# A layernorm, attention and feed-forward layer on eight cores: smaller weight pieces in another order, other passes over the first two token groups, and a reordered start

## The chip, the cores and the metric

The kernel runs as one program on the eight cores of one Trainium2 chip. Each core computes two of the sixteen sequences, with no exchange between cores. The time is device microseconds of the slowest core. Times of single instructions come from one profiled execution; the profile is that of its slowest core, core 6, unless a core is named.

## The reference

```python
xn = layernorm(x, eps=1e-5)                      # x: 16 x 2048 x 1024, float32
# attention, one head of 128, causal
Q, K, V = xn @ Wq, xn @ Wk, xn @ Wv              # 1024 x 128 each
attn = softmax(causal(Q @ K.T * 128 ** -0.5)) @ V @ Wo
# feed-forward, 1024 -> 4096 -> 1024
hidden = xn @ W1 + b1
phase = cos(theta) * w_real + sin(theta) * w_imag
q = hidden + phase * (w_imag * sin(theta + hidden * 0.1)) * 0.1
out = x + attn + relu(q) @ W2 + b2
```

## The kernel before, in words

**Tiling.** A core has 4096 tokens, in 16 groups of 256 (`GT`), each of two tiles of 128. The 4096 features of the feed-forward are 32 chunks of 128. A **unit** (g, c) is one group and one chunk: `f1` (line 497) multiplies the chunk's columns of W1 by the group's normalized tokens `xn`, 8 products into a bank of `psW` (line 506); ScalarE takes the sine of it into `ss` (line 514); VectorE makes `u` from sine and bank (line 519), which frees the bank; then `relu` (line 526) writes `rb`, one of 12 buffers, on ScalarE (line 532) for some early units and on VectorE (line 536) for all others. Units alternate between two psW banks, so unit u waits for the `u` of unit u - 2. A **turn** of `f2` multiplies `rb` by the chunk's rows of W2, 4 products into the four banks `psO` (line 587).

**Passes.** From group 2 on, units run group by group, and the 32 turns of a group add up in psO. Groups 0 and 1 share the loading of the weights: units of both groups take turns (group 0 is `HEAD` = 5 units ahead), and since psO holds one group at a time, their turns are cut into passes over ranges of chunks (`passes`, line 472). At the end of a pass VectorE adds psO to the residual tile X (`evict`, line 545); the last one or three turns of a pass run merged, bank by bank, behind all of their waits.

**Order.** The order is written out by one loop over slots: slot s issues unit s, then what is planned for that slot (attention, layernorm, transposes), then turns until the next turn is less than `lag` slots behind (`usual_lag`, line 661). Each engine runs its queue in this order, and waits on semaphores.

**Weights.** W1 and W2 are loaded once per core, float32 cast to bfloat16 in the DMA, in pieces of the chunk counts in `PIECES`, each piece with its own semaphore (`l_w1_p`, `l_w2_p`). All are issued from POOL (lines 196 and 203) on one queue, in the order of the calls at the end of `build_nc`; Wqkv and Wo stand between them. In bfloat16 one chunk of either weight is 256 KB.

**Start.** TensorE first multiplies a tile of ones (`idle_work`, line 216), 140 products and later some fills of 8 or 10. The first four token tiles are normalized on VectorE (line 298), transposed on TensorE (line 309) and copied to `xn` on ScalarE (line 321) or VectorE (line 322); group 1 needs the copies of tiles 2 and 3, both on ScalarE.

Of the kernel before, what the change touches and what calls it, by code (L numbers as in the profile page):

```python
# [29 lines left out]
LAG = 5  # L30
# [1 line left out]
XBAR = 4  # L32
WARM = 140
RELU_ACT = 16
HEAD = 5
NWIDE = 6
PIECES = (1, 1, 1, 1, 1, 1, 2, 2, 2, 2, 2, 4, 4, 4, 4)
NPIECE = len(PIECES)
FIRST = [sum(PIECES[:p]) for p in range(NPIECE)]
PIECE_OF = [p for p in range(NPIECE) for _ in range(PIECES[p])]  # L40
MAGIC = 1.5 * 2.0 ** 23
# [50 lines left out]
def build_nc():  # L92
# [17 lines left out]
    with ExitStack() as ctx:  # L110
# [6 lines left out]
        def sem(name):  # L117
            return ctx.enter_context(nc.semaphore(name))
# [39 lines left out]
        act = Queue(sem("s_act"))  # L158
# [19 lines left out]
        def load_x(tile, buf, *free):  # L178
            sp.after(*free)
            t_x[tile] = l_x[buf].start(sp, lambda e: e.dma_start(  # L180
                X[buf][:], x_in[tile * 128:(tile + 1) * 128, :]))
# [9 lines left out]
        def load_w1(p):  # L191
            cols = NCD * PIECES[p] * 128
            src = w1[FIRST[p] * 128 * D:FIRST[p] * 128 * D + 128 * cols].rearrange(
                "(p c) -> p c", p=128)
            dst = W1_sb[:, FIRST[p] * D:FIRST[p] * D + cols]
            t_w1[p] = l_w1[p].start(pool, lambda e: e.dma_start(dst, src))

        def load_w2(p):
            cols = PIECES[p] * D
            src = w2[FIRST[p] * 128 * D:FIRST[p] * 128 * D + 128 * cols].rearrange(  # L200
                "(p c) -> p c", p=128)
            dst = W2_sb[:, FIRST[p] * D:FIRST[p] * D + cols]
            t_w2[p] = l_w2[p].start(pool, lambda e: e.dma_start(dst, src))

        def w1_block(c, k):
            p = PIECE_OF[c]
            at = FIRST[p] * D + (k * PIECES[p] + c - FIRST[p]) * 128
            return W1_sb[:, at:at + 128]
# [5 lines left out]
        def idle_work(n):  # L214
            for _ in range(n):
                pe.do(lambda e: e.matmul(psO[3][:, 0:128], diag[:], diag[:], start=True,
                                         stop=True, skip_group_check=True))
# [48 lines left out]
        def take_bank():  # L266

            b = bank_no[0] % 2
            bank_no[0] += 1
            return b, bank_free[b]  # L270
# [31 lines left out]
        def ln_transpose(tile, tm, tm_key, t_norm, copier):  # L302

            g, tt = divmod(tile, 2)
            b, free = take_bank()
            ps = psA[b][:].bitcast(BF16)
            pe.after(t_norm, t_idn, free)
            for k in range(NCD):
                fn = lambda e, k=k: e.transpose(
                    ps[:, k * 128:(k + 1) * 128], tm[:, k * 128:(k + 1) * 128],  # L310
                    idn_sb[:])
                if k < NCD - 1:
                    pe.do(fn)
            t = pe.mark(fn)
            t_tm_free[tm_key] = t
            copier.after(t, f1_done[g - 3] if g >= 3 else None)
            dst = xn[xn_buf[g]][:].rearrange("p (k n) -> p k n", k=NCD)[
                :, :, tt * 128:(tt + 1) * 128]
            src = ps.rearrange("p (k n) -> p k n", k=NCD)
            t_xn[g, tt] = bank_free[b] = copier.mark(  # L320
                (lambda e: e.copy(dst, src)) if copier is act else
                (lambda e: e.tensor_copy(dst, src)))
# [130 lines left out]
        def weighted(J):  # L453
# [4 lines left out]
            for c in range(qi + 1):  # L458
# [4 lines left out]
                if c < qi:  # L463
# [5 lines left out]

        passes = [(0, 0, 5), (1, 0, 5), (0, 5, 10), (1, 5, 10), (0, 10, 17),
                  (1, 10, 17), (0, 17, 25), (1, 17, 25), (0, 25, 32), (1, 25, 32)]
        passes += [(g, 0, NCF) for g in range(2, NG)]

        units = [(0, c) for c in range(HEAD)]
        for c in range(NCF):
            units.append((1, c))
            if c + HEAD < NCF:
                units.append((0, c + HEAD))  # L480
        units += [(g, c) for g in range(2, NG) for c in range(NCF)]
# [10 lines left out]
        t_sin, t_stt, t_relu = {}, {}, {}  # L492
# [28 lines left out]
                bank[:, 0:GT], ALU.mult, ALU.add))  # L521

        def on_act(u):
            return 0 <= u < RELU_ACT and u % 2 == 0

        def relu(u):
            c = units[u][1]
            i, free = rb_free.pop(0)
            rb_of[u] = rb[i]
            if on_act(u):  # L530
                act.after(t_stt[u], free)
                t_relu[u] = act.mark(lambda e: e.activation(
                    rb_of[u][:], u2[u % 2][:], AF.Relu, bias=b1c[:, c:c + 1]))
            else:
                dve.after(t_stt[u], free)
                t_relu[u] = dve.mark(lambda e: e.tensor_scalar(  # L536
                    rb_of[u][:], u2[u % 2][:], b1c[:, c:c + 1], 0.0,
                    ALU.add, ALU.max))
            rb_ix[u] = i
# [73 lines left out]
        def at(slot, fn):  # L613
            plan.setdefault(slot, []).append(fn)
# [44 lines left out]
            at(base + tb, lambda: trans(b))  # L659

        def usual_lag(slot):
            return max(LAG, min(10, 10 - (slot - 36) // 5))

        lag = {}

        def plan_tile(J, l0, e0, t0, p0):
            for si in range(n_seg(J)):
                at(l0 + si, lambda si=si: logits(J, si))
                at(t0 + 2 * (si // 2), lambda si=si: probs_t(J, si))
            at(e0, lambda: expo(J))  # L670
            at(p0, lambda: weighted(J))

            for slot, less in ((2, 2), (3, 2), (4, 1), (5, 1)):
                lag[e0 + slot] = usual_lag(e0 + slot) - less
# [34 lines left out]
        def add_b2(g, tt, *ready):  # L709
# [7 lines left out]
        tms = [(xn_tm[:], "tm"), (pr[:, 0:D], "p0"), (pr[:, D:2 * D], "p1"),  # L717
               (lg[:, 1024:1536].bitcast(BF16), "lg")]
        sts, norms = {}, {}
# [3 lines left out]
        def stats(tile):  # L723
            sts[tile] = ln_stats(tile, tile)
# [16 lines left out]
        ln_transpose(1, *tms[1], norms[1], dve)  # L741
        idle_work(10)
        stats(2)
        load_w2(0)
        stats(3)
        norm(2)
        norm(3)

        for p in (7, -1, -2, -3, -4, 8, 9):
            load_w1(p) if p > 0 else load_w2(-p)  # L750
        t_wqkv = l_wqkv.start(pool, lambda e: e.dma_start(Wqkv_sb[:], wqkv))
        for p in (-5, -6, 10, -7, 11):
            load_w1(p) if p > 0 else load_w2(-p)
        t_wo = l_wo.start(pool, lambda e: e.dma_start(Wo_sb[:], wo))
        for p in (-8, -9, -10, 12, -11, 13, -12, 14, -13, -14):
            load_w1(p) if p > 0 else load_w2(-p)

        for slot in range(1, HEAD):
            at(slot, lambda: idle_work(8))
        at(2, lambda: ln_transpose(2, *tms[2], norms[2], act))  # L760
        at(3, lambda: ln_transpose(3, *tms[3], norms[3], act))
        at(13, lambda: load_x(4, 4, t_stt[10]))


        def first_attention():
# [23 lines left out]
        for slot in range(64):  # L789
            lag.setdefault(slot, usual_lag(slot))  # L790
# [103 lines left out]
```

## Time and profile before

| | us |
|---|---|
| median of 3 runs | 1030.14 |
| lowest | 1028.88 |
| the profiled execution | 1030.41 |
| its span on the slowest core, core 6 | 1028.9 |
| spans of the eight cores | 1025.3 to 1028.9 |
| TensorE busy on core 6 | 994.8 (97%) |
| VectorE busy | 601.8 (58%) |
| ScalarE busy | 396.3 (39%) |

The span is counted from a core's first instruction to its last; the execution's time has 1.5 us more around it. In the profile, W1_sb and W2_sb both read `W_sb`, since numbers are left out of names; line 506 is always W1 and line 587 always W2. A row of the timeline merges equal instructions that follow each other, and names the idle time before them and what ended it. A few records of matmuls are missing, so a row can show 11 products where the program has 12.

### The profile page before, as it was taken

What the parts mean: (1) busy time and instruction counts of PE and PEld (TensorE: products, weight loads), DVE (VectorE), ACT (ScalarE), POOL (GpSimd) and SP (SyncE); (2) the same over time, 40 slices, a digit from 0 to 9 for tenths busy, and PEclk for the clock granted to TensorE, in tenths of its full rate; (3) what the DMA queues carried; (4) which work ended last, traced back from release to release, by engine and by line L of the source; (5) the groups of instructions that cost most, each with busy time, mean ns of one, the idle gap of its engine ahead of it and who ended that gap; (6) DMA issues with size and microseconds to landing.
All of it is one profiled execution on the core that took longest, in us unless ns stands there. A gap on an engine that the chain in (4) does not pass through costs nothing.

```text
span 1028.9 us, 20971 instructions; the slowest of 8 cores (1025.3 to 1028.9 us)
## 1 busy us (share of the span) xinstructions
PE 994.8 (97%) x7254; PEld 687.5 (67%) x7379; DVE 601.8 (58%) x1511; ACT 396.3 (39%) x742; POOL 75.7 (7%) x132
## 2 busy tenths in 40 slices
PE   8887999999999999999999999999999999999998
PEld 7554656666676666767666676766667666676765
DVE  5565466655666656665555556565565665655544
ACT  3343532343424344353343334234442434435221
POOL 6200010000100000010000101000010100000000
PEclk9998999999999999999999999999999999999999
DMA  9999744333435335264323425232344433514321
GB/s 184 181 175 179 129 82 125 79 65 76 111 86 106 79 89 100 63 133 92 89 41 107 83 68 120 80 82 62 76 111 86 112 77 85 101 42 102 91 54 42
DMA packets 85912, 98.85 MB, mean 96 GB/s; under 512 B 61616, under 2 KB 61744, under 8 KB 84784
## 3 DMA queue, kind: packets, MB, share of 16 engines
q1 hardware_dynamic: 76448, 62.87, 23.8%
q0 software_dynamic: 9216, 34.61, 20.2%
q8 instruction: 60, 0.98, 0.4%
q14 instruction: 44, 0.36, 0.1%
q10 hardware_dynamic: 144, 0.03, 0.0%
HBM read 84.02 MB, written 16.78 MB: 98 GB/s over the span
## 4 chain that ended last, share of the span: by engine, by line
PE 86%; DMA 4%; DVE 3%; issue 3%; ACT 2%; POOL 1%; another core or an unknown queue 1%; DVEq 0%; ACTq 0%; SPq 0%; POOLq 0%
PE psW L506 40%; PE psO L587 38%; DMA W_sb<-w 3%; PE psA L342 3%; PE psA L459 1%; PE psO L566 1%; PE psA L362 1%; PE psA L390 1%; DVE X L545 1%; DVE u L519 1%; ACT pr L414 1%; ACT ss L514 1%; ACT L412 1%; DMA X<-x 0%
## 5 line engine op out<-in xcount | busy, mean ns | idle before, releaser
L506 PE MATMUL psW<-xn,W_sb 128*128 128x256 bf16 x4064 | 519.0, 273 | 5.9 <-DVE u L519 4.4
L587 PE MATMUL psO<-W_sb,rb 128*128 128x512 bf16 x1938 | 488.6, 380 | 20.1 <-DMA W_sb<-w 11.5
L506 PEld LDWEIGHTS psW<-xn,W_sb 128*128 128x128 bf16 x4064 | 395.2, 98 | 135.9 <-issue 8.3
L514 ACT ACTIVATE ss<-psW,ph_sb 128x256 bf16<-128x256 f32 x508 | 237.9, 474 | 582.1 <-PE psW L506 361.8
L519 DVE SCALAR_TENSOR_TENSOR u<-ss,Rp_sb,psW 128x256 f32<-128x256 bf16 x508 | 243.5, 480 | 309.9 <-ACT ss L514 308.7
L587 PEld LDWEIGHTS psO<-W_sb,rb 128*128 128x128 bf16 x2048 | 198.9, 98 | 185.1 <-issue 19.7
L536 DVE TENSOR_SCALAR rb<-u,fp_sb 128x256 bf16<-128x256 f32 x504 | 177.0, 351 | 47.8 <-DVE u L519 22.6
L545 DVE TENSOR_TENSOR X<-psO,X 128x512 f32<-128x512 f32 x96 | 60.2, 683 | 11.6 <-PE psO L587 11.6
L712 POOL DMA_DIRECT2D X<-b2rep x32 | 30.0, 939 | 304.2 <-DMA X<-x 295.2
L288 POOL TENSOR_SCALAR rs<-mv 128x1 f32<-128x1 f32 x32 | 8.5, 267 | 591.8 <-DVE mv L286 549.2
L401 DVE TENSOR_SCALAR_CACHE_REDUCE lg<-psA 128x512 f32<-128x512 f32 (+2 forms) x80 | 48.3, 604 | 0.0
L412 ACT ACT_TABLE_LOAD x32 | 41.1, 1283 | 0.6
L417 ACT ACT_TABLE_LOAD x32 | 41.1, 1283 | 0.6
L414 ACT ACTIVATE pr<-lg,mx 128x128 bf16<-128x128 f32 (+15 forms) x32 | 38.5, 1202 | 0.4
L342 PE MATMUL psA<-xn,Wqkv_sb 128*128 128x256 bf16 x256 | 30.6, 273 | 0.0
L342 PEld LDWEIGHTS psA<-xn,Wqkv_sb 128*128 128x128 bf16 x256 | 25.1, 98 | 2.9
L298 DVE TENSOR_SCALAR xn_tm<-X,mv,rs 128x1024 bf16<-128x1024 f32 x29 | 23.5, 812 | 1.2 <-POOL rs L291 1.2
L419 DVE RECIPROCAL sm<-sm 128x1 f32<-128x1 f32 x32 | 5.2, 163 | 32.5 <-ACT pr L414 32.4
L283 DVE BATCH_NORM_STATS2 bn<-X 128x6 f32<-128x512 f32 x32 | 22.0, 687 | 1.8 <-DMA X<-x 1.8
L390 PE MATMUL psA<-K_fm,Q_fm 128*128 128x512 bf16 (+3 forms) x66 | 22.5, 340 | 0.1
L284 DVE BATCH_NORM_STATS2 bn<-X 128x6 f32<-128x512 f32 x32 | 21.6, 676 | 0.0
L459 PE MATMUL psA<-pT,V_tm 128*128 128x128 bf16 x272 | 20.4, 219 | 0.3 <-DVE u L519 0.3
(60 smaller groups left out, 264.2 us busy)
## 6 DMA issues: line engine op xcount, KB each, us to landing
X<-x SPq DMA_DIRECT2D x60, 512.0 KB, 5.3
X<-b2rep POOLq DMA_DIRECT2D x32, 512.0 KB, 5.4
out<-X SPq DMA_DIRECT2D x64, 256.0 KB, 3.2
W_sb<-w POOLq DMA_DIRECT2D x8, 1024.0 KB, 74.3
W_sb<-w POOLq DMA_DIRECT2D x10, 512.0 KB, 30.4
W_sb<-w POOLq DMA_DIRECT2D x12, 256.0 KB, 11.3
Wqkv_sb<-wqkv POOLq DMA_DIRECT2D x1, 768.0 KB, 25.5
pT<-pr SPq DMA_TRANSPOSE x26, 3.5
```

The source lines that it names most:

```text
L342: fn = lambda e, k=k, col=col, w=w: e.matmul(psA[b][:, col:col + GT], w[:, k * DK:(k + 1) * DK], xg[:, k * GT:(k + 1) * GT], start=(k == 0 ...
L390: fn = lambda e: e.matmul(psA[b][:, 0:w], Q_fm[:, half * 128:(half + 1) * 128], K_fm[:, si * 512:si * 512 + w], start=True, stop=not last, ...
L401: t = dve.mark(lambda e: e.tensor_scalar(lg[:, si * 512:si * 512 + w], psA[b][:, 0:w], 1.0, None, ALU.mult, ALU.max, accum_out=mx[:, si:si ...
L412: act.do(lambda e: e.preload_act_table_set("exp_and_others"))
L414: state["exp"] = t_exp[J] = act.mark(lambda e: e.activation(pr[:, 0:n], lg[:, 0:n], AF.Exp, bias=mx[:, 4:5], accum_out=sm[J % 2][:, 0:1]))
L417: act.do(lambda e: e.preload_act_table_set("trig_and_small"))
L506: fn = lambda e, k=k: e.matmul(bank[:, 0:GT], w1_block(c, k), xg[:, k * GT:(k + 1) * GT], start=(k == 0), stop=(k == NCD - 1), skip_group_ ...
L514: t_sin[u] = act.mark(lambda e: e.activation(sines, bank[:, 0:GT], AF.Sin, scale=0.1, bias=ph_sb[:, c:c + 1]))
L519: t_stt[u] = dve.mark(lambda e: e.scalar_tensor_tensor(u2[u % 2][:], sines, Rp_sb[:, c:c + 1], bank[:, 0:GT], ALU.mult, ALU.add))
L536: t_relu[u] = dve.mark(lambda e: e.tensor_scalar(rb_of[u][:], u2[u % 2][:], b1c[:, c:c + 1], 0.0, ALU.add, ALU.max))
L545: partial[g, i] = bank_out[i] = dve.mark(lambda e: e.tensor_tensor(xt[:, h * 512:(h + 1) * 512], psO[i][:], xt[:, h * 512:(h + 1) * 512], ...
L587: fn = lambda e, i=i, tt=tt, h=h, u=u, c=c: e.matmul(psO[i][:], rb_of[u][:, tt * 128:(tt + 1) * 128], W2_sb[:, c * D + h * 512:c * D + (h ...
```

## The change

Pieces of W1 and W2 have one chunk (the first six) or two (thirteen more); before, eight of the thirty had four. The order in which POOL issues them is new. Group 0 runs 3 units ahead instead of 5, the passes of groups 0 and 1 have 6, 6, 6, 7 and 7 chunks instead of 5, 5, 7, 8 and 7, and `lag` is 9 up to slot 61 and 5 from there on, instead of falling from 10 to 5 in steps. The relus of units 0 and 2 move from ScalarE to VectorE. The transposes of tiles 2 and 3 both stand in slot 2, each followed by 16 fill products, and slots 0 and 1 have 8 each. The load of token tile 4 is issued in slot 16, behind the `u` of unit 14, instead of slot 13, behind that of unit 10.

```diff
-HEAD = 5
+HEAD = 3
 NWIDE = 6
-PIECES = (1, 1, 1, 1, 1, 1, 2, 2, 2, 2, 2, 4, 4, 4, 4)
+PIECES = (1,) * 6 + (2,) * 13
...
-        passes = [(0, 0, 5), (1, 0, 5), (0, 5, 10), (1, 5, 10), (0, 10, 17),
-                  (1, 10, 17), (0, 17, 25), (1, 17, 25), (0, 25, 32), (1, 25, 32)]
+        passes = [(g, a, b) for a, b in ((0, 6), (6, 12), (12, 18), (18, 25), (25, 32))
+                  for g in range(2)]
...
         def on_act(u):
-            return 0 <= u < RELU_ACT and u % 2 == 0
+            return 4 <= u < RELU_ACT and u % 2 == 0
...
         def usual_lag(slot):
-            return max(LAG, min(10, 10 - (slot - 36) // 5))
+            return 9 if slot < 62 else LAG
...
         stats(2)
-        load_w2(0)
         stats(3)
...
-        for p in (7, -1, -2, -3, -4, 8, 9):
-            load_w1(p) if p > 0 else load_w2(-p)
+        def load_all(*pieces):
+            for which, p in pieces:
+                (load_w1 if which == 1 else load_w2)(p)
+
+        load_all((2, 0), (2, 1), (2, 2), (2, 3), (2, 4), (2, 5), (1, 7), (1, 8))
         t_wqkv = l_wqkv.start(pool, lambda e: e.dma_start(Wqkv_sb[:], wqkv))
-        for p in (-5, -6, 10, -7, 11):
-            load_w1(p) if p > 0 else load_w2(-p)
+        load_all((2, 6), (1, 9), (2, 7), (2, 8), (1, 10))
         t_wo = l_wo.start(pool, lambda e: e.dma_start(Wo_sb[:], wo))
-        for p in (-8, -9, -10, 12, -11, 13, -12, 14, -13, -14):
-            load_w1(p) if p > 0 else load_w2(-p)
-
-        for slot in range(1, HEAD):
-            at(slot, lambda: idle_work(8))
-        at(2, lambda: ln_transpose(2, *tms[2], norms[2], act))
-        at(3, lambda: ln_transpose(3, *tms[3], norms[3], act))
-        at(13, lambda: load_x(4, 4, t_stt[10]))
+        load_all((1, 11), (2, 9), (1, 12), (2, 10), (2, 11), (1, 13), (1, 14), (2, 12),
+                 (1, 15), (2, 13), (2, 14), (2, 15), (1, 16), (1, 17), (1, 18), (2, 16),
+                 (2, 17), (2, 18))
+
+        at(0, lambda: idle_work(8))
+        at(1, lambda: idle_work(8))
+        for tile in (2, 3):
+            at(2, lambda tile=tile: ln_transpose(tile, *tms[tile], norms[tile], act))
+            at(2, lambda: idle_work(16))
+        at(16, lambda: load_x(4, 4, t_stt[14]))
```

Three places in the order of instructions. First POOL's issues of weight pieces from the load of Wo on, before:

```order
L754 DMA Wo_sb<-wo 128x1024
L203 DMA W_sb<-w 128x2048 x3
L196 DMA W_sb<-w 128x4096
L203 DMA W_sb<-w 128x4096
L196 DMA W_sb<-w 128x4096
L203 DMA W_sb<-w 128x4096
L196 DMA W_sb<-w 128x4096
L203 DMA W_sb<-w 128x4096 x2
```

and after the change (line 196 is W1, line 203 is W2; 1024 columns are one chunk):

```order
L755 DMA Wo_sb<-wo 128x1024
L196 DMA W_sb<-w 128x2048
L203 DMA W_sb<-w 128x2048
L196 DMA W_sb<-w 128x2048
L203 DMA W_sb<-w 128x2048 x2
L196 DMA W_sb<-w 128x2048 x2
L203 DMA W_sb<-w 128x2048
L196 DMA W_sb<-w 128x2048
L203 DMA W_sb<-w 128x2048 x3
L196 DMA W_sb<-w 128x2048 x3
L203 DMA W_sb<-w 128x2048 x3
```

No piece of four chunks is left, and the two weights alternate in steps of one to three pieces of two chunks.

The second place is TensorE at its start, from the first W1 product to the first of group 1 (which waits for `s_act`, the copies on ScalarE), before without its last rows:

```order
L506 MATMUL psW<-xn,W_sb 128x256 [waits l_w1_1]
L506 MATMUL psW<-xn,W_sb 128x256 x7
L216 MATMUL psO<-diag 128x128 x8
L506 MATMUL psO<-xn,W_sb 128x256 [waits l_w1_2]
L506 MATMUL psO<-xn,W_sb 128x256 x7
L216 MATMUL psO<-diag 128x128 x8
L309 MATMUL psA<-idn_sb,pr 128x128 [waits s_dve]
L309 MATMUL psA<-idn_sb,pr 128x128 x7
L506 MATMUL psO<-xn,W_sb 128x256 [waits l_w1_3]
```

and after:

```order
L506 MATMUL psO<-xn,W_sb 128x256 [waits l_w1_2]
L506 MATMUL psO<-xn,W_sb 128x256 x7
L309 MATMUL psA<-idn_sb,pr 128x128 [waits s_dve]
L309 MATMUL psA<-idn_sb,pr 128x128 x7
L216 MATMUL psO<-diag 128x128 x16
L309 MATMUL psA<-idn_sb,lg 128x128 [waits s_dve]
L309 MATMUL psA<-idn_sb,lg 128x128 x7
L216 MATMUL psO<-diag 128x128 x16
L506 MATMUL psO<-xn,W_sb 128x256 [waits s_act]
L506 MATMUL psO<-xn,W_sb 128x256 x7
L506 MATMUL psO<-xn,W_sb 128x256 [waits l_w1_3]
```

The first product of group 1 stands behind three units of group 0 instead of five, and the units of chunks 3 and 4 come behind it.

The third place is TensorE at the end of the fifth pass (group 0, the third range of chunks), before:

```order
L506 MATMUL psW<-xn,W_sb 128x256 [waits s_dve]
L506 MATMUL psW<-xn,W_sb 128x256 x7
L587 MATMUL psO<-W_sb,rb 128x512 [waits l_w2_10,l_w2_11]
L587 MATMUL psO<-W_sb,rb 128x512 x11
L506 MATMUL psW<-xn,W_sb 128x256 [waits s_dve]
L506 MATMUL psW<-xn,W_sb 128x256 x7
```

and after:

```order
L587 MATMUL psO<-W_sb,rb 128x512 [waits l_w2_10]
L587 MATMUL psO<-W_sb,rb 128x512 x3
L506 MATMUL psW<-xn,W_sb 128x256 [waits s_dve]
L506 MATMUL psW<-xn,W_sb 128x256 x7
L587 MATMUL psO<-W_sb,rb 128x512 [waits l_w2_11]
L587 MATMUL psO<-W_sb,rb 128x512 x11
```

Before, piece 11 of W2 holds chunks 16 to 19 and the merged turns are 14 to 16; now it holds chunks 16 and 17 and the merged turns are 15 to 17.

## Rows read from the trace of the kernel before

**Rows 1.** Windows: span; PE, PEld, DVE, ACT, POOL busy us; PEclk; DMA share; GB/s.

```profile
94.00:100.00 6.00, 5.71 (x17) 2.45 (x18) 2.77 (x5) 0.00 (x0) 0.00 (x0) 0.51 1.04 203
178.00:1028.90 850.90, 841.00 (x6018) 579.15 (x6124) 498.56 (x1262) 329.25 (x610) 46.35 (x76) 1.00 0.37 85
```

**Rows 2.** Timeline of PE, 0 to 185 us: start, length, line, instruction, [idle before].

```profile
14.47 2.17 PE L506 MATMUL psW<-xn,W_sb 128*128 128x256 bf16 x16 [0.61 <-DMA W_sb<-w]
...
18.43 0.61 PE L309 MATMUL psA<-idn_sb,pr 128*128 128x128 bf16 x8
...
23.59 1.03 PE L506 MATMUL psO<-xn,W_sb 128*128 128x256 bf16 x8 [1.46 <-ACT xn L321]
...
30.91 1.04 PE L506 MATMUL psW<-xn,W_sb 128*128 128x256 bf16 x8
...
32.65 1.04 PE L506 MATMUL psW<-xn,W_sb 128*128 128x256 bf16 x8
36.17 2.75 PE L587 MATMUL psO<-W_sb,rb 128*128 128x512 bf16 x12 [2.48 <-DMA W_sb<-w]
...
60.96 2.75 PE L587 MATMUL psO<-W_sb,rb 128*128 128x512 bf16 x11 [3.16 <-DMA W_sb<-w]
...
94.29 4.90 PE L587 MATMUL psO<-W_sb,rb 128*128 128x512 bf16 x11 [5.91 <-DMA W_sb<-w]
98.99 1.48 PE L506 MATMUL psW<-xn,W_sb 128*128 128x256 bf16 x8
...
177.94 1.04 PE L506 MATMUL psW<-xn,W_sb 128*128 128x256 bf16 x8
```

**Rows 3.** Waits of PE, 14 to 178 us: total us, times, longest.

```profile
PE psO L587 <- DMA W_sb<-w: 11.5, 3, 5.9
PE psW L506 <- DVE u L519: 3.9, 8, 1.1
PE psO L587 <- DVE X L545: 1.6, 5, 0.7
PE psO L506 <- ACT xn L321: 1.5, 1, 1.5
PE psO L587 <- DVE rb L536: 1.3, 2, 0.7
```

**Rows 4.** DMA issues near 25.2, 26.8, 27.9, 28.4, 31.6, 31.5 us; last: us to landing.

```profile
W_sb<-w POOLq DMA_DIRECT2D x1, 512.0 KB, 35.9
W_sb<-w POOLq DMA_DIRECT2D x1, 512.0 KB, 46.9
W_sb<-w POOLq DMA_DIRECT2D x1, 512.0 KB, 53.2
W_sb<-w POOLq DMA_DIRECT2D x1, 1024.0 KB, 58.6
W_sb<-w POOLq DMA_DIRECT2D x1, 1024.0 KB, 93.5
X<-x SPq DMA_DIRECT2D x1, 512.0 KB, 10.1
```

**Rows 5.** Timeline of ACT, 19.9 to 21 us.

```profile
20.00 0.51 ACT L532 ACTIVATE rb<-u,fp_sb 128x256 bf16<-128x256 f32 x1 [2.78 <-DVE u L519]
...
20.77 1.00 ACT L321 COPY xn<-psA 128x1024 bf16<-128x1024 bf16 x1
```

**Rows 6.** The page's groups: busy us, mean ns of one; idle before, its releaser.

```profile
L536 DVE TENSOR_SCALAR rb<-u,fp_sb 128x256 bf16<-128x256 f32 x504 | 177.0, 351 | 47.8 <-DVE u L519 22.6
```

**Rows 7.** Cores: span, mean granted clock.

```profile
core 3: 1027.3 us, clock 0.994
...
core 6: 1028.9 us, clock 0.996
```

**Rows 8.** Waits of PE on core 3, 14 to 178 us.

```profile
PE psO L587 <- DMA W_sb<-w: 7.5, 3, 4.9
```

## What the change will do to the time

> **What bounds the kernel now.** I read the profile in this order: the windows, the waits of TensorE, TensorE's timeline, the DMA issues, and last the cores. The windows [rows 1] show that from 178 us on TensorE is busy 841.0 of 850.9 us, and that part has the same instructions in the same order after the change. So the whole question is the head, from the first W1 product at 14.47 us to the start of unit 70 at 177.94 us [rows 2].
>
> That head lasts 163.5 us. I count its TensorE work from the program before and price it with the timeline: a W1 unit of 8 products and a W2 turn of 4, each of 2048 columns, take 1.74 us together (30.91 to 32.65 [rows 2]), and 8 fill products or transposes of 128 columns, at the same cost per column, about 0.45. 135 units and turns at 0.87 are 117.5 us, and Q, K, V, the attention products, the shares of Wo, the transposes and 32 fill products make 20.8. Together 138.3 us. The other 25.2 us are not work, and the waits [rows 3] say what they are: 11.5 us for W2 pieces (three waits), 3.9 for `u` on VectorE (which frees psW), 1.6 for evictions, 1.3 for relus on VectorE, 1.5 for a copy of xn1 on ScalarE. After the longest weight wait, 5.9 us, the clock is granted at 0.51 from 94 to 100 us [rows 1], between its levels of 2.4 and 1.2 GHz: the W2 products at 94.29 take 4.90 us for 11 records, where the 12 at 36.17 take 2.75, and the unit behind takes 1.48 instead of 1.04 [rows 2]. That is 2.6 us more. 2.8 us stay without a name.
>
> The weight waits are a matter of order. The stream of pieces is full (DMA share 1.04 [rows 1]), but at 94.29 us TensorE waits for one chunk, number 16, that opens a four-chunk piece, and ahead of that piece the queue has landed 1024 KB of W1 (issued near 28.4, landed 58.6 later, at 87.0 [rows 4]) whose first user is the unit at 98.99 [rows 2].
>
> **The change part by part.** The landing of each piece I take from the bytes ahead of it in the queue, since these add up to the same total before and after. The anchors: 3840 KB at 36.17 us, 7424 KB at 60.96, 12288 KB at 94.29 (the ends of the three waits [rows 2]; 25.2 + 35.9 = 61.1 says the same of the second [rows 4]), and all 17408 KB at 31.6 + 93.5 = 125.1 [rows 4]. Between the anchors that is 145, 146 and 166 KB per us. The need of a piece is 14.47 us plus the work ahead of it in the new order plus the waits so far.
>
> *Start.* The first token copy of xn1 begins at 20.77 us although its transposes begin at 18.43 and end near 18.9, because a relu stands ahead of it in ScalarE's queue, which waited 2.8 us for VectorE and began at 20.00 [rows 2, 5]. Now the first four relus are on VectorE, and ScalarE does the two copies behind three sines. TensorE reaches the first xn1 product after 3 units, 4 fills of 8, and 2 tile transposes, near 20.7; the second copy ends near 20.9 (transposes near 19.4 to 19.8, copy 1.0). The wait of 1.5 us shrinks to about 0.25: 1.2 us gained. VectorE does two relus more (0.35 us each [rows 6]) while TensorE is in units that do not need them; if that cover is gone they cost 0.7. The 16 additional fill products cost 0.9.
>
> *First pass.* It now ends with chunk 5. The merged turns of chunks 3 to 5 stand behind 13 units, 3 turns, 48 fills and 16 transposes, 17.6 us of work, so they are asked for near 32.6. 3584 KB land at 36.17 - 256/145 = 34.4. The wait is 1.8 us, where 2.5 stood [rows 2].
>
> *Third pass end, chunks 9 to 11.* 7424 KB again, so 61.0. Asked for after 25 units, 15 turns and the rest, 41.4 us of work: 55.9, plus 0.25, plus 1.8, plus some 0.9 of waits for VectorE: 58.9. The wait is 2.1 us, where 3.2 stood.
>
> *Fifth pass end, chunks 15 to 17.* The piece with 16 and 17 now ends at 10752 KB, which land at 61.0 + 3328/146 = 83.8. Asked for after 37 units and 27 turns, 66.6 us of work: 81.1 plus about 6 of waits is 87. No wait, and no fall of the clock: 5.9 + 2.6 gone. All later pieces land 5 us or more ahead of their need by the same sums; the last lands at 125 and is asked for near 143.
>
> So 11.5 + 2.6 becomes 3.9: 10.2 gained.
>
> *Lag.* It is 9 up to slot 61, where it fell from 10 to 5. The two waits for relus (1.3 us), late in the head at lag 6 and 5, should go: 1.3 gained. The sudden step to 5 at slot 62 puts five turns behind each other on TensorE; evictions at pass ends cost 1.6 now, and I let that stand. The waits for `u` (3.9) I leave as they are: bounds are 0, since lag 9 puts more W2 turns between units, and about double, since a denser TensorE leaves VectorE less slack.
>
> *POOL and SP.* Eight more DMA issues on POOL hold nothing: its next work is the layernorm of tile 4 at slot 21. On SP the load of tile 4 moves behind the scale-add of unit 14, near 40.4 us; it landed 10.1 us after issue [rows 4], so near 50.5, and VectorE asks for it behind unit 21, near 52.9. Nothing, at worst some 2 us.
>
> Sum for core 6: 1.2 - 0.9 + 10.2 + 1.3 = 11.8 us, and its execution of 1030.4 us (span 1028.9 [rows 7], 1.5 us around it) would take 1018.6. But the slowest core sets the time, and core 6 had the most weight waits. Core 3 has 7.5 instead of 11.5 [rows 3, 8] and a span of 1027.3 [rows 7]: it gains 4.0 less, 7.8, and comes to 1019.5, 1021.0 with the 1.5. Between 1018.6 and 1021.0 I forecast **1020 us**. The median before, 1030.14, is 0.3 below the profiled execution.
>
> **The rivals.**
>
> *The waits for weights are replaced by waits for VectorE.* The weight waits gave VectorE time to catch up. If waits for `u` and evictions double (5.5 us more), or tile 4 comes 2 us late in VectorE's queue, the gain shrinks to 2 to 6 us: 1024 to 1028. Against it: `u` holds TensorE up for 3.9 us of 163.5 [rows 3], and its relus of 0.35 us [rows 6] are short beside the 1.74 us of a unit and a turn.
>
> *The waits for VectorE go too.* With lag 9 and the relus untangled, up to 5.5 + 2.8 more: 1012 to 1016.
>
> *A full stream cannot be helped.* If every wait is only moved to the next piece, 14.1 us stay and the rest brings 1.6: 1028.8. The Trainium skill's "Perfetto Trace Analysis", section "DMA Optimizations", says that splitting DMAs helps if the DMA engines are generally idle; here they are at a share of 1.04. By that rule the forecast is 1028.8, by the rows 1020, because the rows show 1024 KB landed 12 us before use ahead of a piece that was late. The same holds if the head's gain is given back behind it, for which I see no place: the load and the accumulate of b2 have some 6 us to spare.
>
> *Slower than before: the smaller pieces slow the stream.* Two 512 KB pieces landed between 26.8 + 46.9 = 73.7 and 27.9 + 53.2 = 81.1, 138 KB per us; the six of 1024 KB between 87.0 and 125.1, 161 [rows 4]. At 138 from 61 us on, the pieces land at 85.1 (chunk 17) and 133.3 (last), still ahead of 87 and 143: no loss. It costs from about 120 KB per us on, and makes the kernel slower than 1030 below 106, where the last piece lands at 155 us. No row is near that. The Trainium skill's "DMA: Bandwidth & Descriptors" advises 1 MiB or more per DMA (section "Bandwidth") and fits a fixed 2.0 us to each ("Anatomy of one DMA"). By an estimate from that page the eight additional DMAs would bring the last piece 16 us later, to 141: the margin is used up but no time is lost. The rows speak for much less than 2.0 us in series.
>
> **How the numbers follow.** Forecast, 1016 to 1024: 0.64. VectorE in the place of the weights, 1024 to 1028: 0.13. Its waits gone too, below 1016: 0.12. Full stream or gain given back, 1028 to 1031: 0.07. Slow stream, above 1030: 0.04. The range 1013 to 1028 holds the first, the second and most of the third, 0.85; VectorE's bounds (0 and double) lie within it. A change of 2%, 20.6 us, is about what a measurement of this kernel can tell from none. Faster by that would need nearly all of the 25.2 us that are not work: 0.02. Slower by that would need a stream far under 100 KB per us: 0.02. Within 2%: 0.96.
>
> **What will show it.** In TensorE's waits, W2 pieces should hold two waits near 34 and 61 us of about 2 us each, and none near 85 to 95; the granted clock there should stay at 1.00. The wait for the ScalarE copy should be under 0.5 us. Unit 70 should start near 166 us on core 6. If waits for `u` are above 8 us, the first rival holds; if weight waits follow each other behind 61 us, the stream is slower than its bytes say, or order was not the cause. If unit 70 starts near 166 us and the time stays at 1030, something behind the head takes the gain.

## The result, and the profile after

| | before | after |
|---|---|---|
| median, us | 1030.52 | 1017.78 |
| lowest, us | 1028.88 | 1017.11 |
| ratio after to before, with its 95% interval | | 0.9882 [0.9863, 0.9902] |
| the profiled execution, us | 1030.41 | 1018.68 |
| spans of the eight cores, us | 1025.3 to 1028.9 | 1014.2 to 1016.9 |
| TensorE busy on the slowest core | 97% | 98% |

The change gains 12.2 us (1.2%, interval 1.0 to 1.4%): 1017.78, where 1020 was forecast with a range of 1013 to 1028. The four runs after lie between 1017.11 and 1018.68. The medians, here and below, take in every run, and where one of them was slow (one of the four before, at 1065.78 us) they lie too high, so gains are read from the ratios, which use fast runs alone. The slowest core of the profiled execution is now core 3; core 6 is shown as well, since the prediction's sums are its.

The windows of core 6 after: span, busy time of PE, PEld, DVE, ACT and POOL, granted clock, DMA share, GB/s.

```profile
88.00:94.00 6.00, 6.00 (x44) 4.13 (x43) 4.89 (x14) 2.21 (x5) 0.00 (x0) 1.00 1.06 208
94.00:100.00 6.00, 6.00 (x57) 4.39 (x55) 1.58 (x6) 4.45 (x9) 0.00 (x0) 1.00 1.00 168
100.00:166.00 66.00, 62.88 (x458) 41.65 (x457) 44.01 (x108) 25.71 (x52) 5.30 (x8) 1.00 0.70 139
166.00:1014.00 848.00, 844.59 (x6112) 577.71 (x6109) 497.17 (x1260) 328.40 (x608) 45.53 (x76) 1.00 0.39 85
```

From 94 to 100 us TensorE is busy all the time at a clock of 1.00, where before it was granted 0.51 [rows 1]. TensorE's timeline on core 6 says when the same work is reached: start, length, line, instruction, count, and in brackets the idle time ahead and what ended it.

```profile
15.27 1.03 PE L506 MATMUL psW<-xn,W_sb 128*128 128x256 bf16 x8 [0.39 <-DVE xn L322]
...
22.55 2.78 PE L506 MATMUL psO<-xn,W_sb 128*128 128x256 bf16 x24 [0.35 <-ACT xn L321]
...
35.59 2.75 PE L587 MATMUL psO<-W_sb,rb 128*128 128x512 bf16 x12 [0.91 <-DMA W_sb<-w]
...
61.12 2.75 PE L587 MATMUL psO<-W_sb,rb 128*128 128x512 bf16 x12 [0.72 <-DMA W_sb<-w]
...
88.46 2.75 PE L587 MATMUL psO<-W_sb,rb 128*128 128x512 bf16 x12
...
106.46 1.03 PE L506 MATMUL psW<-xn,W_sb 128*128 128x256 bf16 x8 [1.19 <-DVE u L519]
...
163.81 1.04 PE L506 MATMUL psW<-xn,W_sb 128*128 128x256 bf16 x8
```

The three W2 waits of [rows 2], 2.48, 3.16 and 5.91 us, are now 0.91, 0.72 and none; the third set of twelve products takes 2.75 us instead of 4.90. The last row is unit 70: 163.81 instead of 177.94, 14.1 us earlier, and the span of core 6 is 14.0 us shorter (1028.9 to 1014.9). From unit 70 to the end it is 851.1 us, and was 851.0. So all of the gain lies in the head, and nothing of it is given back behind it.

TensorE's waits on core 6, 14 to 166 us (total us, times, longest), against [rows 3]:

```profile
PE psW L506 <- DVE u L519: 3.2, 6, 1.2
PE psO L587 <- DMA W_sb<-w: 1.6, 2, 0.9
PE psO L587 <- DVE X L545: 1.1, 5, 0.2
PE psW L506 <- DVE xn L322: 0.4, 1, 0.4
PE psO L506 <- ACT xn L321: 0.4, 1, 0.4
PE psW L506 <- DMA W_sb<-w: 0.3, 1, 0.3
PE psA L309 <- DVE rb L536: 0.3, 1, 0.3
PE psA L309 <- DVE lg L298: 0.2, 1, 0.2
```

W2 has gone from 11.5 to 1.6 us, and the relu wait ahead of W2 products (L587, 1.3) is gone. What is left longest is `u`, 3.2 instead of 3.9. On core 3, the slowest, W2 costs even less (0.8), and one wait of another kind stands out, that for the first token tile; it had 7.5 us of W2 waits before [rows 8]:

```profile
PE psW L506 <- DVE u L519: 3.8, 7, 1.2
PE psA L309 <- DVE xn_tm L298: 3.1, 1, 3.1
PE psO L587 <- DVE X L545: 1.1, 5, 0.2
PE psO L587 <- DMA W_sb<-w: 0.8, 2, 0.5
```

That 3.1 us is a late start: core 3's first W1 product is at 17.80 us, those of the other cores at 15.22 to 16.13 (before: 14.47 to 16.56 over the eight). Its unit 70 starts at 165.59 us, 1.4 to 2.8 us later than on the others, and its span is 1.3 to 2.7 us longer than theirs. So the late start fits its being the slowest core of this execution.

The page's group of W2 products before (core 6), and its two costliest groups and its weight queue after (packets, MB, share of 16 engines):

```profile
L587 PE MATMUL psO<-W_sb,rb 128*128 128x512 bf16 x1938 | 488.6, 380 | 20.1 <-DMA W_sb<-w 11.5
...
L506 PE MATMUL psW<-xn,W_sb 128*128 128x256 bf16 x4064 | 519.2, 273 | 4.5 <-DVE u L519 4.3
L587 PE MATMUL psO<-W_sb,rb 128*128 128x512 bf16 x2048 | 505.5, 379 | 2.0 <-DVE X L545 1.1
...
q0 software_dynamic: 10368, 34.61, 20.8%
```

The W2 products are not faster (379 ns, before 380); the gain is in the last column, 2.0 us of idle time ahead of them on core 3, where core 6 had 20.1 before. The queue moves the same 34.61 MB in as large a share of time (20.2% before).

### The profile page after: what moved, and what is told of

Its sections match the earlier page's. It is cut to its first block, busy times and chain, and to the rows that moved or that the text cites. A ratio compares the mean times of both kernels' runs of the same rounds, so it can differ in the third digit from the quotient of the medians.

```text
span 1016.9 us, 21145 instructions; the slowest of 8 cores (1014.2 to 1016.9 us)
## 1 busy us (share of the span) xinstructions
PE 1000.6 (98%) x7395; PEld 689.4 (68%) x7395; DVE 602.2 (59%) x1513; ACT 395.7 (39%) x740; POOL 79.2 (8%) x140
## 3 DMA queue, kind: packets, MB, share of 16 engines
q0 software_dynamic: 10368, 34.61, 20.8%
HBM read 84.02 MB, written 16.78 MB: 99 GB/s over the span
## 4 chain that ended last, share of the span: by engine, by line
PE 92%; DVE 3%; DMA 2%; issue 2%; ACT 1%; POOL 1%; DVEq 0%; SPq 0%; ACTq 0%; POOLq 0%
PE psW L506 41%; PE psO L587 41%; PE psA L342 3%; PE psA L459 1%; PE psA L390 1%; PE psA L362 1%; PE psO L566 1%; DMA W_sb<-w 1%; DVE X L545 1%; DMA X<-x 1%; DVE bn L283 0%; DVE bn L284 0%; DVE u L519 0%; POOL W_sb L203 0%; ACT ss L514 0%
## 5 line engine op out<-in xcount | busy, mean ns | idle before, releaser
L587 PE MATMUL psO<-W_sb,rb 128*128 128x512 bf16 x2048 | 505.5, 379 | 2.0 <-DVE X L545 1.1
L587 PEld LDWEIGHTS psO<-W_sb,rb 128*128 128x128 bf16 x2048 | 198.7, 98 | 170.6 <-issue 4.9
L390 PE MATMUL psA<-K_fm,Q_fm 128*128 128x512 bf16 (+2 forms) x80 | 27.8, 347 | 0.0
```

Of the source, the lines that this page charges most:

```text
L390: fn = lambda e: e.matmul(psA[b][:, 0:w], Q_fm[:, half * 128:(half + 1) * 128], K_fm[:, si * 512:si * 512 + w], start=True, stop=not last, ...
L587: fn = lambda e, i=i, tt=tt, h=h, u=u, c=c: e.matmul(psO[i][:], rb_of[u][:, tt * 128:(tt + 1) * 128], W2_sb[:, c * D + h * 512:c * D + (h ...
```

## The experiments

**Theory:** TensorE waited because the order of bytes in the full weight queue did not fit the order in which the program asks for them; order, passes and lead bring the two together. **Rivals:** it is the size of the pieces; it is what goes easier on VectorE (lag, relus); it is the start. Each experiment is the kernel after, or before, with one thing or one group of things changed. They ran in four groups on different chips, whose times of the kernel before were 1030.6 to 1031.9; so I compare ratios to it (0.001 is 1.03 us; the kernel after has 0.9882), and microseconds only within a group.

| kernel | median, us | ratio to before | 95% interval |
|---|---|---|---|
| late pieces as before | 1025.74 | 0.9954 | 0.9937 to 0.9972 |
| late bytes as before, pieces of two | 1021.84 | 0.9912 | 0.9895 to 0.9929 |
| order of use, pieces as before | 1017.63 | 0.9874 | 0.9857 to 0.9891 |
| before with pieces of two | 1023.69 | 0.9924 | 0.9900 to 0.9948 |
| gradual lag | 1020.70 | 0.9904 | 0.9889 to 0.9920 |
| first relus on ScalarE | 1018.00 | 0.9873 | 0.9852 to 0.9895 |
| no fill products | 1018.27 | 0.9880 | 0.9862 to 0.9897 |
| tile 4 early | 1018.00 | 0.9880 | 0.9864 to 0.9895 |
| before with pieces of two and lag 9 | 1025.55 | 0.9932 | 0.9918 to 0.9946 |
| more relus on ScalarE | 1019.00 | 0.9878 | 0.9864 to 0.9892 |
| weights ahead of the angles | 1019.99 | 0.9885 | 0.9871 to 0.9899 |
| lead of 5 with all else in the head | 1026.02 | 0.9941 | 0.9928 to 0.9955 |

### Order or size: three versions of the late pieces

The first puts pieces of four and the order of before back from chunk 16 on:

```diff
-PIECES = (1,) * 6 + (2,) * 13
+PIECES = (1, 1, 1, 1, 1, 1, 2, 2, 2, 2, 2, 4, 4, 4, 4)
...
+        load_all((1, 11), (2, 9), (2, 10), (1, 12), (2, 11), (1, 13), (2, 12),
+                 (1, 14), (2, 13), (2, 14))
```

> The changed kernel, but from chunk 16 on the pieces have four chunks and stand in the order of before (W1 20 to 23 ahead of W2 16 to 19). Theory (order and size of the late pieces decide): the turns of chunks 15 to 17, asked for near 88 us, wait for W2 16 to 19, which is 12288 KB into the queue and lands near 94: one wait of 5 to 7 us there and a granted clock near half behind it, so 5 to 9 us more than the changed kernel: 1023 to 1027. Rival (the equal passes and the lead of 3 units did it): no such wait, 1017 to 1019.

Measured: 1025.74 (0.9954), 7.4 us slower than the kernel after by the ratios. TensorE's W2 waits on its slowest core, core 3, in the timeline:

```profile
35.03 2.75 PE L587 MATMUL psO<-W_sb,rb 128*128 128x512 bf16 x12 [0.54 <-DMA W_sb<-w]
60.36 2.75 PE L587 MATMUL psO<-W_sb,rb 128*128 128x512 bf16 x12 [0.70 <-DMA W_sb<-w]
94.84 5.28 PE L587 MATMUL psO<-W_sb,rb 128*128 128x512 bf16 x12 [6.96 <-DMA W_sb<-w]
```

and the windows of the same core:

```profile
88.00:94.00 6.00, 0.00 (x0) 0.00 (x0) 1.89 (x6) 0.93 (x3) 0.00 (x0) 0.66 1.08 211
94.00:100.00 6.00, 5.16 (x13) 1.84 (x14) 2.08 (x3) 0.00 (x0) 0.00 (x0) 0.50 0.98 165
```

The third wait of before is back, with its fall of the clock: 0.50 is the lower level of 1.2 GHz, against 2.4 GHz at 1.00, and TensorE had stood still from 88 to 94 us. The wait and the slow products (5.28 instead of 2.75) make 9.5 us, of which 7.4 show in the time.

The second keeps before's order of bytes but cuts each four into two twos:

```diff
...
+        load_all((1, 11), (1, 12), (2, 9), (2, 10), (1, 13), (1, 14), (2, 11), (2, 12),
+                 (1, 15), (1, 16))
+        load_all((2, 13), (2, 14), (1, 17), (1, 18), (2, 15), (2, 16), (2, 17), (2, 18))
```

> The changed kernel with its pieces of two, but from chunk 16 on in the byte order of before. W2 16 and 17 end at 11776 KB and land near 91, asked for near 88. Theory: a wait of 2 to 4 us there and no fall of the clock, 1019.5 to 1022, about half way between the changed kernel and the one with four-chunk pieces. Rival (size alone matters, not order): no wait, 1017 to 1019. Rival (order alone matters): the same time as with four-chunk pieces, 1023 to 1027.

Measured: 1021.84, half way, as expected (0.9912, between 0.9874 of the next kernel and 0.9954): W2 chunks 16 and 17 no longer wait for the rest of their piece, but still for W1 that is used later. Core 6:

```profile
91.69 5.28 PE L587 MATMUL psO<-W_sb,rb 128*128 128x512 bf16 x12 [2.93 <-DMA W_sb<-w]
```

The wait is as long as expected; that the clock falls behind it (5.28 us for twelve products) was not expected.

The third keeps the pieces of four and only sorts them by first use:

```diff
-PIECES = (1,) * 6 + (2,) * 13
+PIECES = (1, 1, 1, 1, 1, 1, 2, 2, 2, 2, 2, 4, 4, 4, 4)
...
+        load_all((1, 11), (2, 9), (2, 10), (2, 11), (1, 12), (2, 12), (1, 13), (2, 13),
+                 (1, 14), (2, 14))
```

> The changed kernel with pieces of four chunks from chunk 16 on, in the order of first use. W2 16 to 19 then ends at 11264 KB and lands near 87 to 88, just as it is asked for. Theory (what stands ahead of a piece decides): 0 to 1 us of waits there, 1017 to 1019. Rival (pieces of two are needed): 3 us of waits or more, 1020.5 or above. If the smaller pieces slow the stream, the last piece lands earlier here than with pieces of two: near 125 instead of 127 us.

Measured: 1017.63 (0.9874), the same as the kernel after, and 8.1 us faster than the first of the three, which has the same pieces and differs in their order alone. On its slowest core, core 7:

```profile
35.83 2.75 PE L587 MATMUL psO<-W_sb,rb 128*128 128x512 bf16 x12 [0.58 <-DMA W_sb<-w]
61.92 2.75 PE L587 MATMUL psO<-W_sb,rb 128*128 128x512 bf16 x12 [1.41 <-DMA W_sb<-w]
95.55 1.03 PE L506 MATMUL psW<-xn,W_sb 128*128 128x256 bf16 x8 [0.81 <-DMA W_sb<-w]
```

So the order does it; the size is not needed, and the rival of size falls. Cutting pieces is worth some 4 us where the order is bad (0.9954 to 0.9912) and nothing where it is good (0.9874 and 0.9882). The Trainium skill's "Perfetto Trace Analysis", section "DMA Optimizations", names splitting for DMA engines that are generally idle. Here they were at a share of 0.98 to 1.08 in the windows of the first of these kernels, and splitting under the old order still paid. Order paid twice as much.

### Before with the new pieces alone

```diff
-PIECES = (1, 1, 1, 1, 1, 1, 2, 2, 2, 2, 2, 4, 4, 4, 4)
+PIECES = (1,) * 6 + (2,) * 13
...
+        load_all((2, 0), (2, 1), (1, 7), (2, 2), (2, 3), (2, 4), (1, 8), (1, 9))
...
+        load_all((2, 5), (2, 6), (2, 7), (1, 10), (2, 8))
...
+        load_all((1, 11), (2, 9), (1, 12), (2, 10), (2, 11), (1, 13), (1, 14), (2, 12),
+                 (1, 15), (2, 13), (2, 14), (2, 15), (1, 16), (2, 16), (1, 17), (1, 18),
+                 (2, 17), (2, 18))
```

Lead, passes, lag and start stay as before; the pieces stand in that program's own order of use, but for two that stand a little early.

> The kernel before with pieces of two and the order of first use of its own passes; passes, lead, lag and start stay as they were. Theory: of its three W2 waits the first (2.5 us) stays, the second (3.2) falls to at most 1.5, the third (5.9) and the half clock behind it (2.6) go: 8 to 10 us gained, 1020 to 1022. Rival (the passes are needed to bring use and landing together): less than 5 us gained, 1025 or above.

Measured: 1023.69 (0.9924), some 7.8 us faster than before, and slower than the expected 1020 to 1022. The waits near 61 and 94 us are gone, but the first one is not, and on core 3 the clock falls behind it:

```profile
39.08 4.43 PE L587 MATMUL psO<-W_sb,rb 128*128 128x512 bf16 x12 [3.70 <-DMA W_sb<-w]
```

New pieces in the order of use are thus some 60% of the gain on this program (0.0076 of 0.0118). What makes the rest was tried from both ends.

### The lag

In the kernel after, a lag that falls in steps:

```diff
-            return 9 if slot < 62 else LAG
+            return max(LAG, min(10, 10 - (slot - 42) // 5))
```

> The changed kernel with a lag of 10 up to slot 46, from there falling by one every five slots to 5, in the manner of before. Theory (the lag of 9 up to slot 61 took away the two waits for relus late in the head, 1.1 to 1.3 us): they come back, 0.5 to 1.5 us slower than the changed kernel, 1018.3 to 1019.3. Rival (the lag brings nothing): 1017.3 to 1018.3 and no wait for a relu above 0.3 us.

Measured: 1020.70 (0.9904), by the ratios 2.3 us above the kernel after and 2.5 to 3.2 above three other kernels of its group that differ little from that one (0.9873 to 0.9880, in the next part): more than expected. Core 6's waits:

```profile
PE psW L506 <- DVE u L519: 5.0, 8, 1.6
PE psO L587 <- DVE X L545: 2.2, 7, 0.9
PE psO L587 <- DVE rb L536: 0.9, 1, 0.9
```

Not only a relu wait comes back: `u` grows from 3.2 to 5.0 and evictions from 1.1 to 2.2. These three are 3.8 us more, while the W2 waits on this core go (1.6 us after).

The lag of 9 up to slot 61 put into the kernel before with the new pieces:

```diff
-            return max(LAG, min(10, 10 - (slot - 36) // 5))
+            return 9 if slot < 62 else LAG
```

> The kernel before with the pieces of two in its own order of first use (which alone gave 1023.7), and now with the lag of 9 up to slot 61 too. Theory (the lag adds to the order of pieces, whatever the passes): 2 to 3 us faster than with the pieces alone, 1020.7 to 1021.7, with the waits for relus gone and those for u and for evictions lower by 1 to 2 us together; what is left to the changed kernel, about 3 us, is the passes, the lead and the start. Rival (the lag helps only with the equal passes): 1023 to 1024.5.

Measured: 0.9932, no better than 0.9924 without it. With old passes and lead, lag 9 asks for W2 earlier than it can land. The longest such wait is that of core 0; the other cores wait 1.9 to 5.0 us there, instead of 1.4 to 3.7 without this lag:

```profile
42.10 5.12 PE L587 MATMUL psO<-W_sb,rb 128*128 128x512 bf16 x12 [7.58 <-DMA W_sb<-w]
```

The waits for relus (1.1 to 1.3 us) are gone as expected, and evictions fall from 2.0 to 1.3, but `u` grows from 3.8 to between 4.2 and 4.8. The piece order was that of the lag before and no longer the program's own order of use, so this run does not tell the lag's own worth there; it shows that the parts don't add up singly.

### The start, part by part

Four small edits of the kernel after. The first relus back on ScalarE:

```diff
-            return 4 <= u < RELU_ACT and u % 2 == 0
+            return 0 <= u < RELU_ACT and u % 2 == 0
```

> The changed kernel with the relus of units 0 and 2 on ScalarE again. Theory (a relu that waits for VectorE held the token copies): the wait of the first product of group 1 for the copy, 0.4 us now, grows to 1.4 to 2 us; the W2 wait near 35 us (0.5 to 0.9) takes part of it up, so 0.5 to 1.3 us slower, 1018.3 to 1019.1. Rival (the copies are not on the path): 1017.3 to 1018.3.

Measured: 1018.00, no difference (0.9873 against 0.9882). The wait for the copy did come back (1.67 us at 23.73 us on core 6, against 0.35), but TensorE then waited less for W2: 0.74 us in the mean of the eight cores (all weight waits, 14 to 170 us) against 1.32. A part of the 1.2 us is made up so; the rest lies within the interval.

All 48 fill products of slots 0 to 2 left out:

```diff
-        at(0, lambda: idle_work(8))
-        at(1, lambda: idle_work(8))
...
-            at(2, lambda: idle_work(16))
```

> The changed kernel without the 48 fill products between the first units. The prediction charged 0.9 us for the 16 that the change adds. Theory now (they stand in time in which TensorE would wait for the normalization of tile 3 and its copy): 1017.3 to 1018.3, the waits ahead of the transposes and of group 1 grow by what the fill took. If they are on the path: 0.5 to 1.5 us faster. If the idle time lowers the granted clock: the granted clock between 15 and 30 us falls below 1.00 and it is 1 to 4 us slower.

Measured: 1018.27, no difference. TensorE waits where it filled, and on core 6 its clock falls behind that:

```profile
21.44 0.61 PE L309 MATMUL psA<-idn_sb,lg 128*128 128x128 bf16 x8 [1.11 <-DVE lg L298]
23.30 4.43 PE L506 MATMUL psO<-xn,W_sb 128*128 128x256 bf16 x24 [1.25 <-ACT xn L321]
```

The 24 products take 4.43 us instead of 2.78. It costs nothing at the end: this core comes to the W2 pieces later and has no wait for them at all, where the kernel after has 1.6 us.

The load of tile 4 in slot 13 again:

```diff
-        at(16, lambda: load_x(4, 4, t_stt[14]))
+        at(13, lambda: load_x(4, 4, t_stt[10]))
```

> The changed kernel with the load of token tile 4 in slot 13 again, behind the u of unit 10. Its 512 KB then share the DMA engines with the stream between 31 and 42 us. Theory (the first W2 waits are set by the bytes in front of them): the W2 waits near 35 us and the W1 wait near 39 us grow by 0.5 to 1.5 us together, 1018 to 1019.3. Rival: the load is too small to be seen, 1017.3 to 1018.3. A wait of VectorE's statistics for tile 4 in the changed kernel, if there is one, goes, and would make it faster.

Measured: 1018.00, no difference, as the prediction said.

### Two tries for more

Half of the relus up to unit 64 on ScalarE, to relieve VectorE:

```diff
-RELU_ACT = 16
+RELU_ACT = 64
```

> The changed kernel with every second relu on ScalarE up to unit 63, not 15. The largest wait left in the head is for u on VectorE, 3.5 us as a mean over the cores. Theory (VectorE's queue is what is late there, with evictions and layernorm in it): the wait falls by 1 us or more, 1016 to 1017. Rival (ScalarE then is late, since its relu waits for u and the next sine stands behind it): waits for u stay or grow, 1017.5 to 1019.5.

Measured: 0.9878, the same. `u` waits are 3.8 us on core 6, against 3.2 after: no lower. VectorE's timeline on core 6 of the kernel after shows what the longest of them, the 1.19 us that end at 106.46, are made of:

```profile
103.19 2.48 DVE L545 TENSOR_TENSOR X<-psO,X 128x512 f32<-128x512 f32 x4
105.58 0.34 DVE L536 TENSOR_SCALAR rb<-u,fp_sb 128x256 bf16<-128x256 f32 x1
105.84 0.47 DVE L519 SCALAR_TENSOR_TENSOR u<-ss,Rp_sb,psW 128x256 f32<-128x256 bf16 x1
```

Four evictions of a pass end, 2.48 us, stand ahead of the `u`, and one relu of 0.34: relus are the small part.

The weight issues no longer behind the angles:

```diff
-        pool.after(t_sc)
```

> The changed kernel with the issue of the first W1 pieces freed from its wait for the sine of the phases: POOL issues them near 1 us instead of 6, beside the loads of the first token tiles. Theory (after the change the head is bound by TensorE's work from its first product on, and that product waits for the token tiles as much as for W1): the pieces land up to 4 us earlier, W2 waits (1.3 us as a mean) go, but the token tiles land 1 to 3 us later and the first product with them: 1017 to 1020. Rival (the stream still bounds the head): the whole head moves forward, 1014 to 1016.

Measured: 0.9885, the same. POOL issues the first pieces from 1.6 us on instead of 6.3 (core 6), but the token tiles come later, and the first W1 product stands at 16.5 to 18.1 us on the eight cores instead of 15.2 to 17.8. POOL reaches the first W2 piece at 21.8 us instead of 19.6. What is gained by the weights is lost by the tokens.

### Without the lead of three

The kernel before with the new pieces, the new passes and the new lag, in its own order of use, but with HEAD = 5 and the old start:

```diff
-PIECES = (1, 1, 1, 1, 1, 1, 2, 2, 2, 2, 2, 4, 4, 4, 4)
+PIECES = (1,) * 6 + (2,) * 13
...
-        passes = [(0, 0, 5), (1, 0, 5), (0, 5, 10), (1, 5, 10), (0, 10, 17),
-                  (1, 10, 17), (0, 17, 25), (1, 17, 25), (0, 25, 32), (1, 25, 32)]
+        passes = [(g, a, b) for a, b in ((0, 6), (6, 12), (12, 18), (18, 25), (25, 32))
+                  for g in range(2)]
...
+            return 9 if slot < 62 else LAG
...
+        load_all((2, 0), (2, 1), (2, 2), (1, 7), (2, 3), (2, 4), (2, 5), (1, 8), (1, 9))
...
```

> The kernel before with pieces of one and two chunks, the passes of 6, 6, 6, 7 and 7 and lag 9 to slot 61, but with HEAD 5 as before and the start as before; the pieces stand in this order's own sequence of first use. Theory (the lead of 3 makes room for W2 at the first pass end): with a lead of 5, W1 pieces for chunks 8 and 9 are used ahead of W2 of chunks 3 to 5, so 4096 KB instead of 3584 KB must land before the merged turns of chunks 3 to 5; they land near 38, 1.8 us later than before's first wait ended, and are asked for near 32.5. One wait for W2 of 4 to 6 us near 33 to 38 us, perhaps with a fall of the clock behind it, no wait for W2 above 1 us behind 70 us: 1021 to 1025. Rival (passes, lag and order do it all, the lead nothing): no W2 wait above 2 us, 1017 to 1019.5.

Measured: 0.9941, 6.1 us of gain where all together have 12.2. Core 7, the slowest, in the timeline:

```profile
36.49 1.03 PE L506 MATMUL psW<-xn,W_sb 128*128 128x256 bf16 x8 [0.85 <-DMA W_sb<-w]
42.64 4.62 PE L587 MATMUL psO<-W_sb,rb 128*128 128x512 bf16 x12 [5.12 <-DMA W_sb<-w]
```

and in the windows:

```profile
40.00:50.00 10.00, 6.80 (x33) 3.51 (x33) 3.67 (x7) 1.29 (x3) 0.00 (x0) 0.68 1.04 186
50.00:60.00 10.00, 10.00 (x71) 6.68 (x69) 5.91 (x13) 2.77 (x6) 0.00 (x0) 1.00 1.02 165
```

One wait of 5.1 us for W2, its clock loss (4.62 instead of 2.75 us for twelve products), and none for W2 behind it. With a lead of 5 the W1 chunks 8 and 9 are asked for ahead of W2 chunks 3 to 5, so 512 KB more must land before the first pass ends; with a lead of 3 they come behind. The size is as the theory said; the wait ends later than it said, and the time lies 1.0 us above its range. The last of the pieces landed near 42.5 us on this core and at 39.7 to 42.2 on the others, not near 38; half of the 4.6 us on this core may be its later start (first W1 product at 16.78 us, against 14.47 in [rows 2]), the rest is open. A wait of 1.8 us for a relu near 111 us is also there, which the kernel after does not have. The start differs from the kernel after too; its relus, its fills and the load of tile 4 were worth nothing each in that kernel, but the two transposes in one slot were not tried alone. So the 6.1 us are those of the lead and this start together, with the W2 wait and its clock as the largest part.

## Why the prediction was right

The step that carries it held: the waits for W2 were a matter of order. The pieces land in the order in which they stand, and by the sum of bytes ahead of them. Point by point, on core 6:

- **Fifth pass end** (no wait, no fall of the clock, 5.9 + 2.6 us): right. The products at 88.46 us wait for nothing; with the old late pieces the wait of 7.0 us and the half clock are back. The piece with chunks 16 and 17 was forecast to land at 83.8 us. It is the middle one of three that are issued near 30 us (at 30.04), and landed 53.8 later, at 83.9:

```profile
W_sb<-w POOLq DMA_DIRECT2D x3, 512.0 KB, 53.8
```

- **First and third pass ends** (waits of 1.8 and 2.1 us left): 0.91 and 0.72. The second landing was forecast for 61.0 us and came at 61.12, and the first for 34.4 and came at 35.59. It is TensorE that asked 1.5 to 2.1 us later than I had it (60.40 and 34.68 instead of 58.9 and 32.6): it began at 15.27 instead of 14.47, and had some short waits for tiles and W1 that I had not counted. A wait for a piece that lands at a fixed time takes up what TensorE loses ahead of it. So the smaller waits are no gain of their own, and the 3.9 us that the sum left for them were too much: 1.6 were left, because the time of asking left out the later start and the idle time that has no name (some 1.5 us ahead of the second landing, by the prediction's prices of work).
- **Start** (1.2 us gained, 0.9 lost on fills): the wait for the copy did shrink from 1.46 to 0.35 us, but both terms were worth nothing that could be measured, for the same reason: the next W2 landing sets the end of that stretch. I should have charged neither.
- **Lag** (1.3 us): too small. It is worth some 2 to 3 us in the kernel after, because `u` and evictions go with it.
- **VectorE's waits "as they are"**, and the 2.8 us without a name: from the second W2 landing (61 us) to unit 70 I had 105 us on core 6 (166 less 61.0), and it took 102.7 (163.81 less 61.12). By the prediction's own prices 97.8 of its 105 are work (139.2 in all, less 41.4 ahead of that landing). The other 7.3 are 4.6 for `u` and evictions (5.5 less the 0.9 counted ahead) and about the whole 2.8 without a name. Measured behind 61 us were 2.8 for `u`, 1.1 for evictions and 0.3 for a relu; 0.8 is left without a name. By this estimate the nameless idle time makes 2.0 of the 2.4 us: most of it stands ahead of the landing, which takes it up. VectorE gave little: over the whole head `u` went from 3.9 to 3.2, but behind 61 us it rose from 2.0 to 2.8, and evictions fell there from 1.6 to 1.1.
- **POOL and SP**: right, nothing. Eight more issues cost nothing, and neither did the later load of tile 4. By the Trainium skill's "DMA: Bandwidth & Descriptors" ("Anatomy of one DMA") a fixed 2.0 us goes with each DMA. The runs don't show these parts added up in series: in before's order of bytes the last piece landed at 123.5 to 125.5 us over the eight cores with thirty pieces and at 124.3 to 126.0 with thirty-eight, and in the order of use the time was the same (0.9874 and 0.9882).
- **The slowest core**: I let core 3 set the time, at 1021.0, with 7.8 us gained. It did set the time of the profiled execution, but gained 10.4 (1027.3 to 1016.9), although it started 2.1 us later than before (17.80 instead of 15.74). Its head, from the first W1 product to unit 70, went from 160.7 to 147.8 us, 12.9 less. Its sum was off in two places. The W2 waits left on core 3 are 0.8 us and not 3.9. And before, its clock fell once more than that of core 6, behind a wait of 1.95 us for the copy of xn1 (granted clock 0.66 from 25 to 30 us), which the prediction did not look at:

```profile
25.96 4.45 PE L506 MATMUL psW<-xn,W_sb 128*128 128x256 bf16 x24
```

  The kernel after takes 2.78 us for 24 such products. So core 3's sum was 5.1 us too small, and its late start, by luck, took 2.1 of them back. Core 6's was 3.1 too small (14.9 in the head instead of 11.8), and its start took 0.8 back. Both errors have one direction, and the forecast lay 2.2 us too high.

Of the rivals, that VectorE's waits take the place is refuted (`u` is 3.2, not 8), a full stream that cannot be helped as well (the W2 waits fell from 11.5 to 1.6), and a stream slowed by smaller pieces too (the landings just named). That VectorE's waits go along with the weights' came true in part (1.2 us over the head, and the relus).

What the parts are worth depends on the others. Taken out of the kernel after one at a time, the late order with its pieces of four costs 7.4 us, the lead with the start some 6 and the lag 2 to 3: together more than the 12.2 that all give. A lead of 5 costs a W2 wait of 5.1 us where the first pass has six chunks; the kernel before, with five, waits 2.48 us there [rows 2]. New passes were not tried alone. So order is shown as the cause of the largest part; how the other 40% divide among passes, lead, lag and start is open.

## What to carry to other kernels

When one full queue feeds an engine, write down the order in which the program first asks for the pieces and issue them in just that order: it is worth more than cutting them smaller. Then look at what the program asks for early without need (a lead, a lag, the length of a pass), since that moves the bytes that must have landed. And don't book small savings ahead of a wait for a landing: the landing takes them back until it is no longer late.

## What the runs showed that I had not expected

- The clock did not follow from a wait's length alone. Before, 3.16 us of waiting near 61 us left the 11 products behind it at 2.75 us. With the late bytes as before in pieces of two, a wait of 2.93 us was followed by a granted clock of 0.50, on core 6:

```profile
84.00:88.00 4.00, 4.00 (x30) 2.73 (x30) 2.77 (x9) 2.79 (x5) 0.00 (x0) 1.00 1.07 177
88.00:92.00 4.00, 1.07 (x8) 0.57 (x7) 2.41 (x8) 1.80 (x3) 0.00 (x0) 0.85 1.02 225
92.00:94.00 2.00, 2.00 (x6) 0.73 (x5) 0.69 (x1) 0.00 (x0) 0.00 (x0) 0.50 1.04 184
```

  On core 6 of the kernel before with the new pieces, a wait of 2.56 us was enough for ten products to take 3.79 us. In the execution shown four cores kept a mean clock of 1.000 and spans of 1015.8 to 1016.7 us; the four others, at 0.996 to 0.998, took 1018.9 to 1020.9. What decides it these runs don't show.
- The same bytes landed at different times on different cores. In the kernel before with the new pieces, the first W2 wait ended at 36.72 us on core 6 and at 39.08 on core 3. Anchors from one core are good to a few microseconds on another.
- Leaving the fills out, and a stretch at a clock of 0.83 with it (core 6, 20 to 30 us), cost nothing in the end, because a weight landing stood behind it.
